# Column tiles of 128 for the turned maxima and gates, probability products of two groups together, nine probability units

## What was changed

`O0`, `O1` of two groups stand together, four steps behind the last unit of the pair and behind the scores of their step; their `OX` stand together two steps later. The ring `PT` has nine units and is counted on over the bodies. The two parts of the maxima lie in 128-column rows of zeros, at columns 96 to 103, and the matmul that turns them writes all 128 rows. The gates lie in the first eight columns of 128, their turn writes 128 rows, and the bias product takes 128 rows, of which 120 are zeros. Memsets at the start write the zeros.

```diff
@@ -69,7 +69,7 @@
 
 OUT_LEAD = 0
 BODY = 12
-PT_RING = 6
+PT_RING = 9
 STACKS = 3
 LAG = 6
 PARTS_OF_MAX = 2
@@ -101,9 +101,9 @@
     out += [("MS", g, 3 * g + 2) for g in range(GROUPS)]
     out += [("M", g, 3 * g + 4) for g in range(GROUPS)]
     out += [("X", u, u + LAG) for u in range(UNITS)]
-    out += [("O0", g, 3 * g + LAG + 3) for g in range(GROUPS)]
-    out += [("O1", g, 3 * g + LAG + 4) for g in range(GROUPS)]
-    out += [("OX", g, 3 * g + LAG + 6) for g in range(GROUPS)]
+    for g in range(GROUPS):
+        last = 3 * (g | 1) + LAG
+        out += [("O0", g, last + 4), ("O1", g, last + 4), ("OX", g, last + 6)]
     return out
 
 
@@ -140,7 +140,10 @@
     out = []
     for at, (s, b) in enumerate(BODIES):
         for k, (kind, n, step) in enumerate(attention()):
-            group = 0 if engines == "tensor" or kind in ("S", "MS", "M") else 2
+            if engines == "tensor":
+                group = 0.5 if kind in ("O0", "O1") else 0
+            else:
+                group = 0 if kind in ("S", "MS", "M") else 2
             out.append(((BODY * at + step, group, 0, -at, k), (kind, s, b, n)))
         for k, (kind, stage, n, step) in enumerate(FLOW[s] + ((("PAD", 0, 0, -13),) if at == 0 else ())):
             if step < 0:
@@ -170,7 +173,7 @@
     if kind in SETTLED:
         out.append(("dve_step", settled(piece)))
     out += {"LNa": [("var_ready", 1), ("rstd_ready", 1)], "LNb": [("xn_ready", 1)], "XB": [("x_biased", 1)],
-            "MS": [("max_split", 1)], "PAD": [("padded", 3), ("chosen", 1), ("chosen_spread", 16 * (STACKS - 1))], "CT": [("out_stored", 16)],
+            "MS": [("max_split", 1)], "PAD": [("padded", 5), ("chosen", 1), ("chosen_spread", 16 * (STACKS - 1))], "CT": [("out_stored", 16)],
             "Q": [("first_ready0", 1)], "K": [("first_ready1", 1)],
             "SPLIT": [(f"second_ready{n}", 1), (f"third_ready{n}", 1), (f"parts_stored{n}", 16)],
             "LOAD": [(f"stack_loaded{n}", 16 * (len(Q_PARTS) + (piece[1] == 0 and n == 0)))],
@@ -944,7 +947,7 @@
             KS = lb("KS", [P, STACKS, HEADS, PIX], BF16)
             V = lb("V", [P, STACKS, 2, HEADS, SLOT])
             nmax = lb("nmax", [P, 2, GROUPS, 2, 4])
-            nparts = lb("nparts", [P, 2, 2, PARTS_OF_MAX, 4], BF16)
+            nparts = lb("nparts", [P, 2, 2, P], BF16)
             PT = lb("PT", [P, PT_RING, 512])
             OT = lb("OT", [P, 2, PIX])
             chosen = lb("chosen", [P, HEADS // GROUPS], BF16)
@@ -953,8 +956,8 @@
             attnT = lb("attnT", [P, NC2, PIX])
             lg = lb("lg", [P, 6, 2, EXPERTS])
             l1 = lb("l1", [P, 3, 2])
-            gate = lb("gate", [P, 2, 2, EXPERTS])
-            gateT = lb("gateT", [EXPERTS, 2, P])
+            gate = lb("gate", [P, 2, 2, P])
+            gateT = lb("gateT", [P, 2, P])
             acc = lb("acc", [P, 2, CH])
             res = lb("res", [P, 2, NC2, PIX])
 
@@ -1022,6 +1025,10 @@
 
                 return previous(kind, stage, batch, (n - by) % per, (by - n + per - 1) // per)
 
+
+            def pt_slot(piece, unit):
+
+                return (UNITS * body(*piece[1:3]) + unit) % PT_RING
 
             def rows_of(stage):
 
@@ -1168,8 +1175,7 @@
                 if kind == "M":
                     wait(pe, "max_split", ("MS", *piece[1:]))
                     for t in range(2):
-                        mm = pe.matmul(d[MAX_AT:MAX_AT + MAX_ROWS, t * P:(t + 1) * P],
-                                       nparts[:, n % 2, t].rearrange("p r h -> p (r h)"), FB("ident"),
+                        mm = pe.matmul(d[:, t * P:(t + 1) * P], nparts[:, n % 2, t], FB("ident"),
                                        start=True, stop=True)
                 if kind == "X":
 
@@ -1196,14 +1202,14 @@
                     drained(pe, ("O1", stage, batch, n), 1)
                     for j in range(4):
                         pe.matmul(o[32 * j:32 * j + 32, 0:PIX], V[:, at, 0, 4 * n + j, :],
-                                  PT[:, (3 * n + j // 2) % PT_RING, (j % 2) * PIX:(j % 2 + 1) * PIX],
+                                  PT[:, pt_slot(piece, 3 * n + j // 2), (j % 2) * PIX:(j % 2 + 1) * PIX],
                                   start=True, stop=False, skip_group_check=True)
                 if kind == "O1":
                     o = ps[:, 6 + n % 2, :]
                     drained(pe, ("X", stage, batch, 3 * n + 2))
                     for j in range(4):
                         mm = pe.matmul(o[32 * j:32 * j + 32, P:PIX], V[:, at, 1, 4 * n + j, :],
-                                       PT[:, (3 * n + 2) % PT_RING, j * P:(j + 1) * P],
+                                       PT[:, pt_slot(piece, 3 * n + 2), j * P:(j + 1) * P],
                                        start=False, stop=True, skip_group_check=True)
                     mm.then_inc(sems[f"bank_full{6 + n % 2}"], 1)
                 if kind == "OX":
@@ -1227,12 +1233,12 @@
                 if kind == "GT":
                     wait(pe, "gates_ready", ("RT", stage, batch, 3))
                     for t in range(2):
-                        mm = pe.transpose(d[0:EXPERTS, t * P:(t + 1) * P], gate[:, par, t, :], F("ident"))
+                        mm = pe.transpose(d[:, t * P:(t + 1) * P], gate[:, par, t, :], F("ident"))
                 if kind == "GB":
 
                     drained(pe, ("GT", stage, batch, 0))
                     for t in range(2):
-                        mm = pe.matmul(d[:, t * CH:(t + 1) * CH], gateT[:, t, :], M("be")[0:EXPERTS, :],
+                        mm = pe.matmul(d[:, t * CH:(t + 1) * CH], gateT[:, t, :], M("be"),
                                        start=True, stop=True)
                 if kind == "E":
 
@@ -1287,7 +1293,7 @@
                 if kind == "X":
                     full(act, piece)
                     pt_free(act, piece)
-                    act.activation(PT[:, n % PT_RING, :], bank(piece), ACT.Exp).then_inc(drain(piece), 1)
+                    act.activation(PT[:, pt_slot(piece, n), :], bank(piece), ACT.Exp).then_inc(drain(piece), 1)
                 if kind == "O1":
                     full(act, piece)
                     full(act, earlier_unit("OX", stage, batch, n, 2, GROUPS))
@@ -1302,7 +1308,7 @@
                     act.activation(lg[:, 5], lg[:, 1], ACT.Exp).then_inc(sems["router_exp"], 1)
                 if kind == "GT":
                     full(act, piece)
-                    act.activation(flat(gateT), bank(piece)[0:EXPERTS, 0:2 * P], ACT.Copy).then_inc(drain(piece), 1)
+                    act.activation(flat(gateT), bank(piece)[:, 0:2 * P], ACT.Copy).then_inc(drain(piece), 1)
                 if kind == "CT":
                     full(act, piece)
                     wait(act, "out_stored", before(piece, 2))
@@ -1368,6 +1374,8 @@
                 if kind == "SPLIT" and (stage, batch) == (0, 0):
                     split(dve, piece)
                 if kind == "PAD":
+                    dve.memset(nparts[:], 0.0).then_inc(sems["padded"], 1)
+                    dve.memset(gate[:], 0.0).then_inc(sems["padded"], 1)
                     pads = V[:].rearrange("p a t h s -> p (a t h) s")
                     dve.memset(pads[:, :, DH + 1:], 0.0).then_inc(sems["padded"], 1)
                     dve.memset(pads[:, :, DH:DH + 1], 1.0).then_inc(sems["padded"], 1)
@@ -1396,10 +1404,11 @@
                                       bank(piece).rearrange("p (j n) -> p j n", n=w_),
                                       AX.X, ALU.max, negate=True).then_inc(drain(piece), 1)
                 if kind == "MS":
+                    wait(dve, "padded", ("PAD", *BODIES[0], 0))
                     for part in range(3):
                         drained(dve, ("S", stage, batch, 3 * n + part))
                     full(dve, earlier_unit("M", stage, batch, n, 2, GROUPS))
-                    first, second = (nparts[:, n % 2, :, r] for r in range(PARTS_OF_MAX))
+                    first, second = (nparts[:, n % 2, :, MAX_AT + 4 * r:MAX_AT + 4 * r + 4] for r in range(PARTS_OF_MAX))
                     settle(dve.tensor_copy(first, nmax[:, par, n]))
                     dve.tensor_tensor(second, nmax[:, par, n], first, ALU.subtract).then_inc(sems["max_split"], 1)
                 if kind == "OX":
@@ -1457,7 +1466,7 @@
                     settle(dve.tensor_reduce(su, E, AX.X, ALU.add))
                     settle(dve.reciprocal(m, su))
                     settle(dve.tensor_tensor(one, one, E, ALU.mult))
-                    dve.tensor_tensor(gate[:, par], one, wide(m), ALU.mult).then_inc(sems["gates_ready"], 1)
+                    dve.tensor_tensor(gate[:, par, :, 0:EXPERTS], one, wide(m), ALU.mult).then_inc(sems["gates_ready"], 1)
                 if kind == "GB":
                     full(dve, piece)
                     full(dve, ("CT", stage, batch - 1, 0))
```

## What the kernel has to compute

```python
t = _to_tokens(x)                                   # 8 x 256 tokens x 256
t = t + _L2_attn_ref(_ln_t(t), ...)                 # 16 heads of 16, causal, alibi bias
t = t + _L2_ffn_ref(_ln_t(t), weight)               # ternary weight
t = t + _L3_attn_ref(_ln_t(t), w_q, w_k, w_v, w_o)  # 16 heads of 16, causal
t = t + _L3_ffn_ref(_ln_t(t), We, be, Wr, br, Wo, bo)

# both attentions
attn = softmax(q @ k.T / sqrt(16) + bias, axis=-1)
out = attn @ v
# L3 ffn: gates of the two best of 8 experts
expert_outputs = einsum('bsd,ehd->bseh', X, We) + be
combined = sum(top_k_weights[..., None] * gathered, axis=2)
out = combined @ Wo.T + bo
```

## Baseline

| | before |
|---|---|
| time, median of 3 (range) | 712.61 us (711.42 to 714.7) |
| profiled execution, its own time | 712.78 us |
| its span | 711.0 us |
| TensorE matmul, busy | 636.5 us (90%), 4151 instructions |
| TensorE weight load, busy | 393.0 us (55%) |
| VectorE, busy | 450.6 us (63%) |
| ScalarE, busy | 324.3 us (46%) |
| GpSimd, busy | 120.9 us (17%) |
| 200 to 300 us: TensorE, VectorE, ScalarE busy | 98.74, 68.92, 58.63 us |
| 200 to 300 us: granted clock, DMA share | 1.00, 0.78 |
| 600 to 711 us: TensorE, VectorE, ScalarE busy | 101.02, 61.86, 28.05 us |

### One profiled run, no edit

How to read it: one execution, slowest core, us unless ns; L and a number is a source line. 1 busy time by engine, 2 the same in 40 slices (tenths; PEclk the granted TensorE clock), 3 DMA queues, 4 the chain that set the end, 5 groups by cost and what they waited for, 6 DMA issues and landing times.

```text
span 711.0 us, 11162 instructions
## 1 busy us (share of the span) xinstructions
PE 636.5 (90%) x4151; PEld 393.0 (55%) x4204; DVE 450.6 (63%) x1270; ACT 324.3 (46%) x548; POOL 120.9 (17%) x117
## 2 busy tenths in 40 slices
PE   6877665576999999999999999999999999999897
PEld 2755223363567667666666666555565655554443
DVE  4687658426575775775775776765857576665364
ACT  2477456314555655655655655344433534352110
POOL 2130001132133133132122222011020200000000
PEclk9987987678999999999999999999999999999899
DMA  9300000299965974975894791909166290000000
GB/s 345 169 0 1 0 0 15 50 119 132 120 105 75 99 109 80 87 116 84 74 121 79 69 130 42 97 21 117 13 100 50 61 89 16 1 16 1 16 0 30
DMA packets 83261, 50.64 MB, mean 71 GB/s; under 512 B 4052, under 2 KB 82644, under 8 KB 82900
## 3 DMA queue, kind: packets, MB, share of 16 engines
q1 hardware_dynamic: 83208, 49.94, 48.4%
HBM read 35.11 MB, written 14.68 MB: 70 GB/s over the span
## 4 chain that ended last, share of the span: by engine, by line
PE 61%; DVE 10%; DMA 4%; issue 4%; ACT 2%; SPq 1%; POOL 1%; DVEq 0%; ACTq 0%
PE ps L1241 15%; PE ps L1123 11%; PE ps L1114 7%; PE ps L1187 4%; PE ps L1198 4%; PE ps L1183 4%; PE ps L1106 3%; PE ps L1158 3%; PE ps L1166 3%; PE ps L1212 2%; PE ps L1205 2%; DVE nmax L1395 2%; DMA KS<-parts_dram 2%; PE ps L1161 2%; DVE xn L1353 1%
## 5 line engine op out<-in xcount | busy, mean ns | idle before, releaser
L1395 DVE TENSOR_REDUCE nmax<-ps 128x2 f32<-128x512 f32 (+1 forms) x192 | 130.9, 687 | 82.2 <-PE ps L1166 49.9
L1290 ACT ACTIVATE PT<-ps 128x512 f32<-128x512 f32 x192 | 114.7, 599 | 110.3 <-PE ps L1187 108.2
L1241 PE MATMUL ps<-wm,xnT 128*128 128x512 f32 x256 | 121.2, 604 | 0.0
L1284 ACT ACTIVATE QS<-ps 8x1024 bf16<-8x1024 f32 x64 | 65.0, 1016 | 48.1 <-PE ps L1171 47.3
L1066 POOL TENSOR_TENSOR rstd<-ve,fix 128x2 f32<-128x2 f32 x32 | 22.3, 697 | 355.4 <-DVE ve L1348 355.4
L1187 PE MATMUL ps<-QS,KS 110*128 110x256 bf16 (+3 forms) x512 | 74.5, 247 | 0.0
L1474 DVE SCALAR_TENSOR_TENSOR acc<-ps,gate,acc 128x256 f32<-128x256 f32 x128 | 61.6, 481 | 19.5 <-PE ps L1241 17.0
L1114 PE MATMUL ps<-xnT,wt 128*128 128x256 f32 x256 | 66.5, 409 | 6.5 <-ACT xnT L1257 6.5
L1241 PEld LDWEIGHTS ps<-wm,xnT 128*128 128x128 f32 x256 | 45.5, 192 | 39.6 <-issue 39.1
L1086 POOL TENSOR_TENSOR parts<-rest,fix 128x512 bf16<-128x512 f32 x30 | 38.1, 1271 | 148.0 <-DVE rest L1366 105.5
L1183 PE MATMUL ps<-fixb 128*128 128x256 bf16 (+1 forms) x192 | 60.4, 314 | 1.7 <-DVE nmax L1395 0.3
(11 more groups left out here) (206 smaller groups left out, 922.1 us busy)
## 6 DMA issues: line engine op xcount, KB each, us to landing
parts_dram<-parts SPq DMA_DIRECT2D x32, 384.0 KB, 3.3
QS<-parts_dram SPq DMA_DIRECT2D x96, 128.0 KB
KS<-parts_dram SPq DMA_DIRECT2D x96, 128.0 KB, 9.4
wt<-wt_dram SPq DMA_DIRECT2D x1, 2562.0 KB, 18.5
wm<-wm_dram SPq DMA_DIRECT2D x1, 2449.0 KB, 12.9
xc<-x_dram SPq DMA_DIRECT2D x8, 256.0 KB, 5.3
out_dram<-res SPq DMA_DIRECT2D x8, 256.0 KB, 2.2
w<-w_dram SPq DMA_DIRECT2D x1, 845.0 KB, 7.5
```

What stands on the lines that cost most here:

```text
L1241: mm = pe.matmul(d, normT(stage, batch)[:, c, t * P:(t + 1) * P], M("We", c * EXPERTS * CH + e * 2 * CH, 2 * CH), start=(c == 0), stop=(c ...
L1284: act.activation(QS[MAX_AT:MAX_AT + MAX_ROWS, stack(stage, batch), 4 * n:4 * n + 4, :], bank(piece)[MAX_AT:MAX_AT + MAX_ROWS, 0:PIX].unsqu ...
L1290: act.activation(PT[:, n % PT_RING, :], bank(piece), ACT.Exp).then_inc(drain(piece), 1)
L1395: dve.tensor_reduce(group[:, 0, :] if part == 0 else group[:, 1, 2 * part - 2:2 * part], bank(piece).rearrange("p (j n) -> p j n", n=w_), ...
```

## A guess before measuring

The prediction took TensorE to bound the attention stretch, busy 98.74 of 100 us. From 712.6 us it took 36.5 us of removed tile turns and added 4 us given back, for 680 us, range 668 to 694.

## On the chip

The edit saved 3.2% of the run time.

| | before | after |
|---|---|---|
| time, median of 4 (range) | 713.56 us (711.42 to 714.7) | 689.96 us (689.02 to 694.25) |
| ratio | | 0.9684, interval 0.9636 to 0.9732 |
| profiled execution, its own time / span | 712.78 / 711.0 us | 690.06 / 688.2 us |
| TensorE matmul, busy | 636.5 us | 605.1 us |
| VectorE, busy | 450.6 us | 448.5 us |

The page of the kernel after: busy time of the two main engines, the span in 40 slices of 17.2 us, and the chain by engine.

What follows compares the result with a forecast made beforehand.

Steps and rivals of the forecast that it cites:

- The main cause: TensorE's attention stretch: turns between full 128-column and narrow tiles cost time, 0.18 us per maxima turn, 0.23 us per product visit.
- The gross sum, 36.5 us: TensorE's stream: turns removed at maxima, products and gates save 11.5, 22.1 and 2.9 us, nearly all on the path.
- 64 maxima pieces at 0.18: Turns of the maxima on TensorE: all 64 pieces become full tiles, saving 11.5 us.
- 96 visits of products at 0.23: Probability products on TensorE: pairing two groups cuts 128 visits to narrow tiles to 32, saving 22.1 us.
- The gate term, 2.9 us: Turns of the gates on TensorE: sixteen gate turns at 0.18 us each save 2.9 us.
- 16 bodies x 0.25 = 4 us: Ahead of the attention rows' turn: TensorE waits for VectorE's reciprocal and product after paired output turns, giving back 4 us.
- Slower by bunched pieces and a late ring: Rival: bunched pieces and a late-filling nine-unit ring make TensorE wait over 2.4 us in each of 16 bodies; 715 us; chance 0.03 slower.

## Looking back

### Why the prediction was right on the sum of the turns and short on what came back

The forecast was 680 us in a range of 668 to 694; measured were 689.96 beside 713.56, a ratio of 0.9684 (0.9636 to 0.9732). The gain was 23.6 us where about 32.5 were forecast.

**The main cause** is the one foretold: TensorE, the engine that bounds the attention stretch, loses time at each turn between full 128-column tiles and narrow ones, and the change takes most turns away. By starts in the timeline, the two score matmuls ahead of a narrow piece hold TensorE 0.31 us and ahead of a full one 0.22; a pair of turned maxima held it 0.21 us in a narrow tile and 0.12 in a full one; a second product 0.36 us when a full tile followed and 0.22 inside a pair. With the wide tiles alone the kernel took 703.54 us, with the pairs alone 698.24, both beside 712.49, and the two together gained about the sum. With the larger ring alone it took 712.54 beside 711.44. The Trainium skill, TensorEngine Tiling (Array Packing), section Key Properties, says that changing the tiling mode drains TensorE; the trace agrees, with 0.09 us on the way in and 0.09 to 0.14 on the way out.

**The gross sum, 36.5 us** (64 maxima pieces at 0.18, 96 visits of products at 0.23, 16 gate turns at 0.18), was the right size. With VectorE relieved in both kernels (each maximum over half the columns) the change took 708.88 us to 672.81, 36.1 us by the medians and 34.0 by the spans of the traced executions. That it came so near is in part luck, as misses of both signs are in it: up to the third body 1.7 us were lost where two bodies were to gain 4.2, and the seven steady bodies (the third to the ninth of 16) gained 17.0 instead of 14.7. A steady body gained 2.43 us in this comparison, where the forecast had 2.1. Part of the rest lies in the output turns, which the sum did not have: one directly behind a narrow product held TensorE 0.28 us, one behind full tiles 0.22 (two together 0.44), which is 0.24 us a body.

**The gate term, 2.9 us, had the wrong place.** The narrow gate turns stood directly behind narrow products in seven of eight batches and held TensorE 0.22 us where nothing was waited for; with full tiles they hold it 0.27. What gained there is the product of the turned gates with the biases, whose weights had 8 rows: 0.19 us of its own and 0.10 in the matmuls ahead of it. In all that is 0.24 us in a body with experts, not the 0.36 of two turns.

**What failed is the term "16 bodies x 0.25 = 4 us" for what VectorE gives back.** The whole change gained 23.6 us where it gained 36.1 with VectorE relieved, so VectorE held back 12.5 us (by the traced spans 22.8 of 34.0, so 11.2). Of that 9.1 us lie in the seven steady bodies, where 7.9 us were gained instead of 17.0. The forecast saw that VectorE would be busier (it named about 73% and steps that become its own) but priced only two small operations behind the output turns. The place was wrong too: with the output turns a step apart a steady body still took 25.10 us instead of 25.15. What binds is a stretch in each body where VectorE works with hardly a gap (maxima, their split, statistics, maxima again, normalized rows, at the same pace in both kernels), while TensorE waits for a free bank, for the split maxima and for the normalized rows. Before, products stood between those scores and the turn of the normalized rows; now that step has none and TensorE arrives early. Over those bodies VectorE was busy for 70% only. The Trainium skill, TensorEngine Tiling (Array Packing), section PSUM Bottleneck, says that tiling speeds up TensorE but not the emptying of PSUM, and that after a fourfold speedup the copy out of PSUM may become the limit. Here it was no copy but work of which the maxima taken from PSUM are the largest part, and it bound after a far smaller speedup: 12.5 of 36.1 us.

**All 16 bodies were counted alike, and they are not.** Up to the third body nothing was gained (211.02 us before, 212.14 after): TensorE waits there for others, in the kernel after 3.2 us for the transfer of a stack and 2.5 us for the first split maxima, in the kernel before 2.8 and 2.5 us. Bodies with experts gained 2.27 us each, and 2.83 with VectorE relieved.

**That the column of waits was small was no bound.** It showed 0.57 us a body; relieving VectorE freed 1.52.

**Slower by bunched pieces and a late ring**, the way to the other side that the forecast named, did not happen: there was no wait of 2.4 us in each body, and the DMA share could rise from 0.81 to 0.85 in the steady stretch without holding it. A weak form of it shows once. In the two bodies after the steady ones TensorE waited 1.1 and then 1.9 us for VectorE, and in the second wait its granted clock fell to 0.50 (1.2 of 2.4 GHz) for 6.8 us, which cost 2.9 us by the starts; in the kernel before it stayed at 1.00 there. All four measured kernels with the products in pairs have a fall at this place, of 3.4 or 6.8 us, and none of the four others has one. The total hardly shows it, since near its end the kernel before has a fall of 6.8 us that the kernel after lacks: all four kernels with narrow maxima and gates have one there while matmuls still run, and none of the four with full tiles. One execution of each was traced, so how steady this is stays open.

Left open: which entry of VectorE's list is best moved to break up its full stretch. No run reordered VectorE's work by itself.

### What to carry to other kernels

Count the turns between tile shapes in TensorE's stream and take the price of one from the distance between starts, not from busy shares: TensorE showed 99% busy with some 0.2 us lost at each turn. A stationary of 8 columns filled up with zeros to 128 costs no more columns to stream and spares the turn, but only where it stands among full tiles: behind a narrow product the wide gate turn took 0.27 us against 0.22. Narrow products are best kept side by side. Before booking such a gain, look for stretches of the period in which the next engine has no gap: an engine at 63 to 70% took back a third of it. Compare the granted clock of each stretch, not only its mean: the kernels before and after both have a mean of 0.95, and yet about 3 us in each of two stretches were clock.

### What the runs showed of the hardware

A turn into a 128*8 or 128*32 tile cost TensorE 0.09 us and the turn back 0.09 to 0.14 us, at a granted clock of 1.00; two f32 turns directly behind a narrow product took 0.06 us more (0.28 against 0.22). Tiles of 96, 104, 110 and 128 rows with 128 columns followed each other without any such cost (0.11 us for each 256-column bf16 pass). In bodies with experts the bias product from an 8*128 tile held TensorE for 1.05 us and from a 128*128 tile for 0.86, though it now multiplies 120 rows of zeros, and the eight matmuls ahead of it held it 1.88 and 1.78 us; so a tile of few rows was dearer as well.

A maximum over 256 of 512 columns, strided by two, took VectorE 421 ns against 687.

In the kernel after the granted clock fell from 1.00 to 0.50 (1.2 of 2.4 GHz) while TensorE waited for 1.9 us, shortly behind a wait of 1.1 us, and was back after 6.8 us; in the kernel before it did so in a wait of 1.2 us, shortly behind one of 0.5 us. With half maxima TensorE waited 1.1 and 1.4 us at the same place, and the clock fell only 1 us after the second wait, for 3.4 us.
